# Attention probabilities turned on TensorE instead of a second, transposed score product

**Profiler page.** How to read it: one execution, slowest core, us unless ns; L and a number is a source line. 1 busy time by engine, 2 the same in 40 slices (tenths; PEclk the granted TensorE clock), 3 DMA queues, 4 the chain that set the end, 5 groups by cost and what they waited for, 6 DMA issues and landing times. The chain is left out here.

```text
span 3510.6 us, 50323 instructions
## 1 busy us (share of the span) xinstructions
PE 3010.2 (86%) x14004; PEld 1756.4 (50%) x14004; DVE 2336.8 (67%) x6266; ACT 2512.6 (72%) x5698; POOL 390.5 (11%) x367
## 2 busy tenths in 40 slices
PE   4888888888899888898888898888898888888885
PEld 3355455545455545555545554545554555554543
DVE  3566766667766667766667766677666667666663
ACT  2777667786667777677777677776677776677772
POOL 2101101011101011101011101011111011011000
PEclk8899999999999999999999999999999999999997
DMA  2111111011111011111011111111111111111110
GB/s 78 34 37 49 55 48 46 26 51 48 54 41 45 28 54 48 54 39 45 30 54 48 54 39 41 34 48 54 54 39 39 36 48 54 54 39 39 36 34 9
DMA packets 147129, 154.34 MB, mean 44 GB/s; under 512 B 13696, under 2 KB 130688, under 8 KB 147072
## 3 DMA queue, kind: packets, MB, share of 16 engines
q1 hardware_dynamic: 147072, 153.67, 13.5%
HBM read 103.03 MB, written 50.33 MB: 44 GB/s over the span
## 5 line engine op out<-in xcount | busy, mean ns | idle before, releaser
L988 DVE CUSTOM_DVE_ANT_0 row_scores<-bank,mask 128x512 f32<-128x512 f32 x1024 | 684.2, 688 | 468.1 <-issue 192.7
L771 ACT ACTIVATE row_scores<-row_scores,rowmin 128x512 f32<-128x512 f32 x1024 | 745.3, 729 | 188.9 <-DVE rowmin L988 185.0
L791 ACT ACTIVATE attend_probs<-bank 128x512 f32<-128x512 f32 x1024 | 555.9, 602 | 23.7 <-PE bank L1144 23.5
L1144 PE MATMUL bank<-ks,qs 96*128 96x512 f16 x1024 | 371.7, 401 | 206.0 <-DMA ks<-head_parts 126.0
L662 POOL TENSOR_TENSOR rstd<-veps,minus_half 128x4 f32<-128x4 f32 x128 | 159.6, 1247 | 2683.9 <-DVE veps L897 2683.9
L1144 PE MATMUL bank<-qs,ks 128*128 128x512 f16 x1024 | 395.7, 386 | 30.6 <-ACT attend_probs L791 18.5
L1144 PE MATMUL bank<-maskT,identb 128*128 128x512 bf16 x1024 | 391.7, 383 | 0.0
L708 ACT ACTIVATE hs<-xs,norm_bias,rstd 128x256 f32<-128x256 f32 x384 | 199.7, 591 | 203.8 <-POOL norm_bias L665 203.8
L1144 PEld LDWEIGHTS bank<-ks,qs 96*128 96x128 f16 x1024 | 99.0, 100 | 411.8 <-DMA ks<-head_parts 98.8
L1144 PE MATMUL bank<-w_scored,hT 128*128 128x258 f32 x1024 | 267.1, 394 | 33.5 <-ACT hT L719 33.4
L1144 PE MATMUL bank<-hs,back_probs 128*128 128x256 f32 x1024 | 274.2, 423 | 0.8 <-ACT back_probs L826 0.8
(11 more groups left out here) (124 smaller groups left out, 4976.3 us busy)
## 6 DMA issues: line engine op xcount, KB each, us to landing
adj_in<-in_adj SPq DMA_DIRECT2D x32, 1024.0 KB, 6.3
qs<-head_parts SPq DMA_DIRECT2D x192, 128.0 KB, 2.4
ks<-head_parts SPq DMA_DIRECT2D x192, 128.0 KB, 2.7
x_new<-in_x SPq DMA_DIRECT2D x32, 512.0 KB, 3.5
head_parts<-hi SPq DMA_DIRECT2D x64, 256.0 KB, 2.1
head_parts<-lo SPq DMA_DIRECT2D x64, 256.0 KB, 2.4
out<-result SPq DMA_DIRECT2D x32, 512.0 KB, 3.0
qs<-shift_rows SPq DMA_DIRECT2D x64, 4.0 KB, 1.6
```

The costliest lines, as they stand in the source:

```text
L771: nc.scalar.activation(row_scores[:, slot], row_scores[:, slot], ACT.Exp, scale=-1.0, bias=rowmin[:, gr, n:n + 1], accum_out=row_den[:, gr ...
L791: nc.scalar.activation(attend_probs[:, (gr * NT + q) % P_SLOTS, hh], banks[bank_of["attend", gr, q, hh]][:, :], ACT.Exp, scale=-1.0).then_ ...
L988: nc.vector.tensor_tensor_reduce(out=row_scores[:, (gr * HPG * NT + n) % S_SLOTS], in0=banks[bank_of["scores", gr, hh, t]][:, :], in1=mask ...
L1144: last = nc.tensor.matmul(bank[:, a * width:(a + 1) * width], lhsT, rhs, start=(n == 0), stop=(n == len(sums) - 1))
```

**Timings so far.**

| what | before |
|---|---|
| time, median of 3 | 3505.26 us (3504.18 to 3506.06) |
| the profiled execution: time, span | 3512.43 us, 3510.6 us |
| TensorE (PE) busy | 3010.2 us, 86% of the span |
| ScalarE (ACT) busy | 2512.6 us, 72% |
| VectorE (DVE) busy | 2336.8 us, 67% |
| GpSimd (POOL) busy | 390.5 us, 11% |
| mean granted TensorE clock | 0.97 of full speed |

**Reference program.**

```python
h = jnp.maximum(_layernorm(x, axis=-1), 0.0)
q = heads(h @ Wq.T + bq); k = heads(h @ Wk.T + bk); v = heads(h @ Wv.T + bv)
scores = jnp.einsum('bhnd,bhmd->bhnm', q, k) / math.sqrt(D)
scores = jnp.where(adjacency == 0, -jnp.inf, scores)
w = softmax(scores, axis=-1)
out = jnp.einsum('bhnm,bhmd->bhnd', w, v)
x = x + out.reshape(b, n, e) @ Wo.T + bo
```

**Modification.** The second product, the shift row and its DMA, and the transposed mask are gone. The row of exponentials that `row_exp` has left in SBUF is transposed on TensorE in four 128x128 pieces (`probs_turn`), and the bank is copied to SBUF by ScalarE for 24 of the 32 rows (`probs_copy`) and by VectorE for 8 (`probs_move`). `mix` now handles one tile of queries against all four tiles of keys: 16 products 128 columns wide instead of 4 that are 512 wide. The slots for row scores go from 4 to 6, counted tile by tile, and a slot is held until its row is turned. The orders of all engines are laid out anew; the lists themselves are left out here except the start of TensorE's.

```diff
 PE_ORDER = [
...
+    (1, "scores", 0, 0, 1), (1, "probs_turn", 0, 3, 0), (0, "turn", 0, 0), (2, "project", 3, 2), (1, "scores", 0, 1, 1),
+    (2, "project", 3, 3), (1, "scores", 0, 1, 2), (1, "probs_turn", 0, 0, 0), (1, "scores", 0, 3, 1),
...
-S_SLOTS = 4
+S_SLOTS = 6
 P_SLOTS = 2
...
-        maskT = sb("maskT", [P, NT, N], BF16)
...
+        def slot_of(gr, hh, t):
+            return ((gr * NT + t) * HPG + hh) % S_SLOTS
...
-                    if name == "shift_move":
-                        gr, = args
-                        shift_copied[gr].wait(sp, now.graph)
-                        sp.dma_start(qs_tiles[SPLIT_ROWS:SPLIT_ROWS + 1, gr * HPG * NT:(gr + 1) * HPG * NT],
-                                     shift_rows[:, gr]).then_inc(shift_in[gr].sem, 16)
...
-                    if name == "attend_exp":
...
-                        attend_filled[gr].wait(act, graph, ("attend", gr, q, hh))
-                        nc.scalar.activation(attend_probs[:, (gr * NT + q) % P_SLOTS, hh],
-                                             banks[bank_of["attend", gr, q, hh]][:, :], ACT.Exp,
-                                             scale=-1.0).then_inc(attend_exp_done[gr].sem, 1)
+                    if name == "probs_copy":
+                        gr, hh, t = args
+                        if earliest_of_tile(probs_copied[gr], name, *args):
+                            before, graphs_back = probs_before(gr, t)
+                            mixed[before[0]].wait(act, graph - graphs_back, ("mix", *before))
+                        probs_turned[gr].wait(act, graph, ("probs_turn", gr, hh, t))
+                        nc.scalar.copy(attend_probs[:, (gr * NT + t) % P_SLOTS, hh], banks[bank_of["probs_turn", gr, hh, t]][:, :]
+                                       ).then_inc(probs_copied[gr].sem, 1)
...
-                        nc.vector.tensor_scalar(maskT[:, :, :], adjT[0][:, :, :], 0.0, MASKED, ALU.is_equal,
...
-                        slot_read = row_exp_done[before[0]].count(dve, graph - graphs_back, ("row_exp", *before))
+                        slot_read = probs_turned[before[0]].count(dve, graph - graphs_back, ("probs_turn", *before))
...
-                    if name == "round_shift":
...
+                    if name == "probs_move":
...
+                        probs_turned[gr].wait(dve, graph, ("probs_turn", gr, hh, t))
+                        nc.vector.tensor_copy(attend_probs[:, (gr * NT + t) % P_SLOTS, hh],
+                                              banks[bank_of["probs_turn", gr, hh, t]][:, :]).then_inc(probs_moved[gr].sem, 1)
...
-                    if name == "attend":
-                        gr, q, hh = args
-                        head = gr * HPG + hh
-                        if attend_filled[gr].first(step):
-                            masks_ready.wait(pe, graph)
-                            shift_in[gr].wait(pe, graph)
-                        product(now, step, N, [[(ks[:, head, q * P:(q + 1) * P], qs[:, head]), (identb[:, :], maskT[:, q])]]
-                                ).then_inc(attend_filled[gr].sem, 1)
+                    if name == "probs_turn":
+                        gr, hh, t = args
+                        row_exp_done[gr].wait(pe, graph, ("row_exp", gr, hh, t))
+                        turn(now, step, lambda q: row_scores[:, slot_of(gr, hh, t), q * P:(q + 1) * P]
+                             ).then_inc(probs_turned[gr].sem, 1)
                     if name == "mix":
...
-                        for hh in range(HPG):
-                            e = (gr * HPG + hh) * HD
-                            last = nc.tensor.matmul(bank[hh * HD:(hh + 1) * HD, :], values[:, q, e:e + HD],
-                                                    attend_probs[:, (gr * NT + q) % P_SLOTS, hh], start=(q == 0), stop=(q == NT - 1))
+                        for q in range(NT):
+                            for hh in range(HPG):
+                                e = (gr * HPG + hh) * HD
+                                last = nc.tensor.matmul(bank[hh * HD:(hh + 1) * HD, t * P:(t + 1) * P], values[:, q, e:e + HD],
+                                                        attend_probs[:, (gr * NT + t) % P_SLOTS, hh, q * P:(q + 1) * P],
+                                                        start=(q == 0), stop=(q == NT - 1))
                         last.then_inc(mixed[gr].sem, 1)
```

More of the change, by code:

```diff
@@ L38 @@
 PE_ORDER = [
[L39 to L48, removed]
@@ L54 @@
[L54 to L58, removed]
@@ new lines @@
+    (2, "project", 3, 3), (1, "scores", 0, 1, 2), (1, "probs_turn", 0, 0, 0), (1, "scores", 0, 3, 1),
+    (2, "project", 3, 0), (1, "probs_turn", 0, 0, 1), (1, "scores", 0, 2, 1), (1, "probs_turn", 0, 2, 0),
+    (2, "project", 3, 1), (0, "turn", 0, 1), (1, "probs_turn", 0, 1, 1), (1, "scores", 0, 2, 2), (1, "mix", 0, 0),
+    (1, "scores", 0, 3, 2), (1, "scores", 0, 0, 2), (0, "project", 0, 2), (2, "target", 3), (2, "peak", 3),
+    (1, "probs_turn", 0, 2, 1), (1, "probs_turn", 0, 1, 2), (1, "probs_turn", 0, 2, 2), (1, "scores", 0, 3, 3),
@@ new lines @@
+    (1, "probs_turn", 0, 3, 2), (1, "probs_turn", 0, 3, 1), (0, "project", 0, 3), (1, "scores", 0, 1, 3),
+    (1, "scores", 1, 1, 0), (1, "mix", 0, 1), (1, "scores", 1, 0, 0), (1, "scores", 0, 2, 3), (1, "probs_turn", 0, 0, 2),
+    (1, "probs_turn", 0, 3, 3), (1, "scores", 0, 0, 3), (0, "project", 0, 0), (1, "probs_turn", 0, 1, 3),
+    (1, "scores", 1, 3, 0), (1, "probs_turn", 0, 2, 3), (0, "project", 0, 1), (1, "scores", 1, 1, 1),
+    (1, "probs_turn", 0, 0, 3), (1, "scores", 1, 2, 0), (1, "mix", 0, 2), (1, "probs_turn", 1, 1, 0),
@@ new lines @@
+    (1, "scores", 1, 3, 1), (1, "probs_turn", 1, 0, 0), (1, "mix", 0, 3), (0, "target", 0), (0, "peak", 0),
+    (1, "probs_turn", 1, 1, 1), (2, "gather", 3, 1), (1, "scores", 1, 0, 1), (1, "scores", 1, 2, 1),
+    (1, "scores", 1, 3, 2), (2, "gather", 3, 0), (1, "spread", 0), (1, "probs_turn", 1, 3, 0), (1, "scores", 1, 1, 2),
+    (2, "gather", 3, 2), (1, "probs_turn", 1, 2, 0), (1, "probs_turn", 1, 3, 1), (1, "probs_turn", 1, 0, 1),
+    (1, "scores", 1, 2, 2), (1, "mix", 1, 0), (1, "probs_turn", 1, 1, 2), (1, "scores", 1, 0, 2),
@@ new lines @@
+    (1, "probs_turn", 1, 2, 1), (1, "probs_turn", 1, 3, 2), (1, "scores", 1, 3, 3), (1, "scores", 1, 1, 3),
+    (2, "gather", 3, 3), (1, "scores", 1, 0, 3), (1, "scores", 1, 2, 3), (1, "probs_turn", 1, 0, 2), (1, "mix", 1, 1),
+    (1, "probs_turn", 1, 2, 2), (1, "probs_turn", 1, 3, 3), (1, "probs_turn", 1, 1, 3), (1, "probs_turn", 1, 0, 3),
+    (1, "mix", 1, 2), (1, "probs_turn", 1, 2, 3), (0, "adjacency", 0), (1, "spread", 1), (1, "mix", 1, 3), (1, "census"),
+    (0, "adjacency", 1), (1, "output", 0), (1, "output", 1), (0, "gather", 0, 2), (0, "gather", 0, 0),
@@ new lines @@
+    (0, "gather", 0, 3), (1, "turn", 2, 1), (1, "turn", 2, 0), (0, "gather", 0, 1), (1, "edge", 2), (1, "edge", 3),
+    (1, "edge", 0), (1, "edge", 1), (0, "turn", 1, 0), (0, "turn", 1, 1), (0, "qk", 1), (0, "qk", 0), (0, "qk", 3),
+    (1, "edge_rest"), (1, "edge_turn", 2), (1, "edge_turn", 0), (1, "edge_turn", 3), (1, "edge_turn", 1), (0, "v", 0),
+    (1, "edge_gather", 1), (1, "edge_gather", 3), (1, "edge_gather", 0), (1, "edge_gather", 2), (0, "scores", 0, 1, 0),
+    (0, "qk", 2), (0, "scores", 0, 3, 0), (0, "v", 1), (0, "probs_turn", 0, 1, 0), (0, "scores", 0, 2, 0),
@@ L64 @@
+    (0, "scores", 0, 0, 0), (1, "turn", 3, 1), (1, "turn", 3, 0),
 ]
 DVE_ORDER = [
[L67 to L70, removed]
@@ L122 @@
+    (1, "edge_scale"), (0, "elu_parts", 1), (0, "relu", 1), (0, "turn_copy", 1, 0), (0, "turn_copy", 1, 1),
 ]
 POOL_ORDER = [
-    (3, "edge_clear"), (4, "rstd", 3), (2, "rstd", 0), (2, "convert"), (3, "rstd", 2), (2, "rstd", 1), (2, "add_bias"),
+    (4, "rstd", 2), (3, "rstd", 1), (3, "add_bias"), (2, "rstd", 0), (2, "convert"), (4, "rstd", 3), (3, "edge_clear"),
 ]
 SP_ORDER = [
-    (3, "shift_move", 1), (4, "store"), (1, "load_x"), (1, "load_adj"), (2, "part", 0), (2, "stack", 0), (2, "part", 1),
@@ L130 @@
-    (2, "stack", 1), (2, "shift_move", 0),
+    (1, "load_x"), (2, "part", 0), (2, "stack", 0), (0, "load_adj"), (4, "store"), (2, "part", 1), (2, "stack", 1),
 ]
@@ L151 @@
             "target", "z", "weigh_exp", "outer", "weigh", "adj_apply", "gather", "scores", "rowmax", "row_exp",
-            "round_shift", "fix_exp", "shift", "shift_copy", "attend", "attend_exp", "mix", "invert", "spread", "spread_copy", "divide"}
+            "probs_turn", "probs_copy", "probs_move", "mix", "invert", "spread", "spread_copy", "divide"}
 def family(step):
@@ L383, in gnn_stack_kernel @@
         stacked = [Landed(nc, ctx, f"stacked{gr}", 2 * 3) for gr in range(GROUPS)]
-        shift_in = [Landed(nc, ctx, f"shift_in{gr}") for gr in range(GROUPS)]
         turned = [done(PE_ORDER, "turn", l) for l in range(4)]
@@ L395, in gnn_stack_kernel @@
         scores_filled = [done(PE_ORDER, "scores", gr) for gr in range(GROUPS)]
```

(108 more changed lines are left out.)

140 lines of the change are left out of this document (57 added, 83 removed).

**After the run.** Run time went down by 9.2%.

The changed kernel takes 3184.18 us (median of 4, 3182.88 to 3186.38), against 3505.66 us for the kernel before on the same chip: a ratio of 0.9083, 95% interval 0.9067 to 0.9099, or 321.5 us less.

What follows compares the result with a forecast made beforehand. The prediction took TensorE as the bound (busy 3010 of 3511 us), with ScalarE beside it where the change acts. It summed 3505 + 75 (dearer value product) - 150 (recovered waits) = 3430 us, range 3310 to 3560 us.

Steps and rivals of the forecast that it cites:

- Four transposes cost as much as the second product with its mask: TensorE in attention: four 128x128 f32 transposes 0.43 us against 0.44 us, so 1024 of each cancel.
- The value product gets dearer: TensorE's value product: 32 narrow instructions instead of 8 wide, 1.3 us a step against 1.00 us, about 75 us more.
- Of the waits for the key stack and for the emptying of banks, 385 us, 150 us come back: TensorE's waits for the key stack's DMA and ScalarE's emptying of second-product banks: 150 of 385 us counted as recovered.
- The transposed shift and its mask pass: Small work in attention that the change removes, worth about 25 us.
- VectorE's copies take 140 us off ScalarE where TensorE waits for it: ScalarE's 1024 exponentials become 768 copies, the other 256 go to VectorE: about 140 us off ScalarE in attention.
- The barrier per group is gone, and the new order hides the key stack's DMA: Mid-attention wait for 16 rows goes; other work precedes first scores; no separate size, within the 150 us recovered.
- It ends slower, at 3605 us: Slower case: value products at 1.9 us a step add 230 us, only about 130 us won back; chance of slower 0.33.

**Why the prediction was wrong.**

The prediction was 3430 us, with 3310 to 3560 us as its range; measured were 3184 us against 3505.66 us before. The direction was right, the size was not.

The main cause of the outcome is the new order of the work, with what each step waits for, and not the new instructions. TensorE's time without work fell from 500 to 252 us, and its busy time from 3010 to 2932 us with a granted clock of 0.986 instead of 0.970. The kernel before with the new instructions in its old lists took 3514.9 us, and the changed kernel with the old pair of products in place of the transposes took 3174.0 us. Two parts of the 321.5 us were measured by themselves: with the wait for the key stack put back alone the changed kernel took 135.6 us more, and with VectorE's copies put back on ScalarE 48 us more. That such lists are possible because each row now goes from score product to exponential to transpose by itself is argued from the lists, and not shown by a run.

- *Four transposes cost as much as the second product with its mask (0.43 against 0.44 us), so TensorE's work hardly changes.* Right: 0.44 us in the trace after, and the old kernel with the new instructions took 1.0027 times its own time.
- *The value product gets dearer, 1.3 us a step instead of 1.00 us, about 75 us in all.* This term was mis-sized. The 32 narrow instructions take 1.01 us, and the group's busy time is 278.3 us against 274.0 us. In both kernels the instructions start in fours, 6 to 7 ns apart; then mostly 90 ns pass until the next four where they are 128 columns wide, and 433 ns where they are 512 wide.
- *Of the waits for the key stack and for the emptying of banks, 385 us, 150 us come back; the sum has no other gain.* This is the step that failed: all other idle time and TensorE's busy time were put at nothing. The 150 us themselves were right, in part by luck, since nothing said which share of the 385 us was idle time. In these two waits TensorE's matmuls stood idle for 175 us before (126.0 and 49.2 us) and for 24 us after, 151 us less. But idle time fell by 248 us. The other 97 us are waits that the sum did not have, on balance: for the tiles `heads` (29.9 to 0.3 us), `lo` (28.6 us to none), `hT` (56.6 to 25.7 us), `ha` (31.9 to 15.4 us) and smaller ones. Which part of the new order took each of them away is open.
- Busy time fell by another 78 us, and the sum had no term for it. Much of it is lower clock: before, behind a wait of 2.49 us for the key stack, eight instructions of the edge products (another layer's `edge_gather`) took 3.28 us instead of 1.72 us, with a granted clock of 0.60 over 3.94 us, and the busy time of this group fell from 274.2 to 228.3 us. The transposes of the shift, 17.6 us, are gone. With the key wait put back in the new lists, idle time grew by 99 us and busy time by 30 us. With these sizes the sum is 3505.7 - 151 - 97 - 78 = 3180 us.
- *The transposed shift and its mask pass are worth 25 us of small work.* The sum as it was written left this term out; on its own it would not have brought the measured time into the range.
- *VectorE's copies take 140 us off ScalarE where TensorE waits for it.* Right in kind, but worth 48 us: with all copies on ScalarE, in good places, the kernel took 3232.0 us.
- *The barrier per group is gone, and the new order hides the key stack's DMA.* Right: the waits for the key stack fell from 126.0 to 6.0 us. Before, all 16 score products of a group stand ahead of its first second product, in a phase where VectorE starts a row each 0.61 us and TensorE's product needs 0.22 us, so other layers' work fills the gaps. When four of those steps, the edge products, were moved ahead to hide the key wait, the key waits fell to 17.3 us, those for VectorE rose from 30.2 to 129.0 us, the granted clock fell to 0.936, and the old kernel took 3615.2 us (3632.6 us with the second key wait hidden too). In the new flow 2 score products stand ahead of the first transposes, and the edge products, put ahead of the first score product, hide the DMA.
- *It ends slower, at 3605 us, if narrow products cost 1.9 us a step and the longer chain with two probability slots and three banks wins back little.* Neither came about: 1.01 us a step, and the matmuls' idle time for the emptying of attention's banks fell from 49.2 to 17.8 us.

What stays open: the row-by-row waits, the six slots and the new lists were not taken apart, since the new lists have their first transposes after two score products, which a barrier over 16 rows forbids. That no list whatever would bring the old flow near 3184 us is argued from two edits that made it slower, and not shown.

**What to carry to other kernels.**

Where a step must wait for a whole group of rows, look at how much other work each engine needs beside it before the barrier. Here, work that had filled gaps there could not hide a transfer as well. Count as a gain only waits in which the limiting engine stands idle: of 259 us by which weight loads were held up, the matmuls were idle for 49 us. Then look at all its other waits too, and at the clock behind them, when the lists are laid out anew. Replacing a recomputation by a transpose came with 9% here although both cost TensorE the same; it turned a two-phase flow into a stream of single rows, and the order of the work changed with it. Judge such a change with the two cross versions, new instructions in old lists and old instructions in new lists: here they said in one run each that the instructions are worth nothing.

**What the runs showed of the hardware that was not expected.**

Narrow products in four column groups cost no more than wide ones: 32 instructions of 128 columns in 1.01 us, 8 of 512 columns in 1.00 us. In either case four instructions at a time start 6 to 7 ns apart. Four f32 transposes of 128x128 and a pair of 512-column products in 16-bit types cost the same, 0.43 to 0.44 us.

The granted clock fell in the old lists, to 0.60 over the 3.94 us behind a wait of 2.49 us, and, with the edge products moved ahead, to 0.78 over 23 us in which single score products came 0.61 us apart. In both cases that means that part of the time passed at the lower of the two levels, 1.2 GHz. In the second it cost more than the waits that the edit took away: TensorE was busy for 118 us more, and idle for 15 us less. In the attention stretch of the changed kernel, a third of which is transposes (18.5 of 54.45 us of busy time), the granted clock was 1.00. With the key wait put back in the changed kernel, waits of 2.6 to 3.6 us were followed by 16 instructions at their usual pace (3.46 us from start to start) in 15 of 31 passes, and by slower ones (4.6 to 6.3 us) in 16, so such a wait does not lower the clock every time.

For the same work, eight positions in a single engine's list made 207 us of difference (3439.4 and 3232.0 us): the copy that stood too early idled ScalarE for some 4.36 us a graph, and TensorE for 2.82 us behind it.
